# A gather, pair and rest schedule moved in a DLRM tower, with two of layer 1's split chunks made whole

## The diff under test

- Chunks 2 and 3 of layer 1 are no longer split: each is one f32 matmul on `pairs` instead of three f32r matmuls, and their `pairs_high` and `pairs_low` are not made.
- The gathers of the next tile that are started in a tile's first slabs are 12, over slabs 0 to 3, in place of 15 over slabs 0 to 5; the other 27 (before 24) come in slabs 7 to 15.
- The rest of a tile is loaded in 4 DMAs in place of 8, its rows of the four quarters interleaved; the loads stand ahead of the loads of quarter 0 on SyncE and not behind them. VectorE multiplies the rest after group 3 of slab 11 and not after group 9 of slab 10, and its high and low parts come later too. Its chunk is the last one used in a quarter. The very first quarter has its own small rest.
- The first pairs of a coming quarter, x1's copies and one fold step have other places.
- VectorE's loop over tiles 1 to 14 has `head_slot` 0, which places the head of the loop at the start of a fetch page.

```diff
@@ -28,7 +28,7 @@
 ONES, OTHERS = 2, 3
 CHUNKS = ONES * OTHERS
 CHUNK_SHIFTS = 3
-SPLIT = (2, 3, 4, 5)
+SPLIT = (4, 5)
 NS = len(SPLIT)
 SHIFTED = CHUNK_SHIFTS * FIELDS
 EXTRA = P - SHIFTED
@@ -75,15 +75,15 @@
 KEEP_AT = (1, 3, 4)
 LATER_AT = (3, 4)
 SOONER_AT = (3, 4)
-USE_ORDER = [0, 1, 2, 3, CHUNKS, 4, 5]
-PAIRS_AT = {(2, 1): (2, 0), (0, 1): (1, 1), (0, 3): (1, 2), (0, 6): (1, 3), (1, 1): (1, 4), (1, 3): (1, 5)}
-USE_AT = {(3, 7): (2, 0), (0, 6): (1, 1), (1, 4): (1, 2), (1, 6): (1, 3), (1, 8): (1, CHUNKS),
-          (2, 2): (1, 4), (2, 5): (1, 5)}
-HIGH_AT = {(0, 7): (1, 2), (1, 0): (1, 3), (1, 5): (1, 4), (1, 7): (1, 5)}
-LOW_AT = {(0, 9): (1, 2), (1, 1): (1, 3), (1, 6): (1, 4), (1, 9): (1, 5)}
-REST_AT = (2, 2, 9)
-REST_HIGH_AT = (2, 3, 4)
-REST_LOW_AT = (2, 3, 9)
+USE_ORDER = [0, 1, 2, 3, 4, 5, CHUNKS]
+PAIRS_AT = {(2, 9): (2, 0), (0, 1): (1, 1), (0, 3): (1, 2), (0, 6): (1, 3), (1, 1): (1, 4), (1, 3): (1, 5)}
+USE_AT = {(3, 7): (2, 0), (0, 6): (1, 1), (1, 4): (1, 2), (1, 6): (1, 3), (2, 2): (1, 4),
+          (2, 5): (1, 5), (2, 7): (1, CHUNKS)}
+HIGH_AT = {(1, 5): (1, 4), (1, 7): (1, 5)}
+LOW_AT = {(1, 6): (1, 4), (1, 9): (1, 5)}
+REST_AT = (2, 3, 3)
+REST_HIGH_AT = (2, 3, 7)
+REST_LOW_AT = (3, 0, 1)
 FIRST_REST_AT = (2, 3, 6)
 FIRST_REST_HIGH_AT = (3, 0, 0)
 FIRST_REST_LOW_AT = (3, 0, 3)
@@ -93,11 +93,11 @@
                   (3, 3): (2, 0)}
 FIRST_USE_AT = {(1, 2): (1, 2), (1, 4): (1, 3), (1, 6): (1, 4), (1, 8): (1, 5), (2, 0): (1, 0), (2, 2): (1, 1),
                 (2, 4): (1, CHUNKS)}
-FIRST_HIGH_AT = {(0, 5): (1, 2), (0, 8): (1, 3), (1, 2): (1, 4), (1, 5): (1, 5)}
-FIRST_LOW_AT = {(0, 9): (1, 2), (1, 1): (1, 3), (1, 3): (1, 4), (1, 6): (1, 5)}
-X1_AT = (2, 7)
-SPLIT_AT = (2, 9)
-FOLD_AT = {(0, 6): [1], (1, 6): [2], (2, 3): [3], (2, 6): [4], (3, 1): [5], (3, 3): [6], (3, 6): [7, 0]}
+FIRST_HIGH_AT = {(1, 2): (1, 4), (1, 5): (1, 5)}
+FIRST_LOW_AT = {(1, 3): (1, 4), (1, 6): (1, 5)}
+X1_AT = (2, 8)
+SPLIT_AT = (3, 1)
+FOLD_AT = {(0, 6): [1], (1, 6): [2], (2, 3): [3], (2, 6): [4], (2, 9): [5], (3, 3): [6], (3, 6): [7, 0]}
 P1_AT = (0, 9)
 P2_AT = (0, 3, 9)
 AHEAD = 3
@@ -114,9 +114,9 @@
 
 
 GATHER_SLAB = 7
-EARLY_SLABS = 6
-LATE_TABLES = 24
-FIRST_TABLES = 20
+EARLY_SLABS = 4
+LATE_TABLES = 27
+FIRST_TABLES = 24
 BLOCK_FIELDS = P // DIM
@@ -192,7 +192,7 @@
         rest_pairs = sb("rest_pairs", [P, QCOLS])
         rest_other = sb("rest_other", [P, QCOLS])
         pairs = sb("pairs", [P, CHUNKS, QCOLS])
-        pairs_high = sb("pairs_high", [P, NS, QCOLS], f32r)
+        pairs_high = sb("pairs_high", [P, BATCH // QCOLS, QCOLS], f32r)
         pairs_low = sb("pairs_low", [P, NS, QCOLS], f32r)
         w1_high = sb("w1_high", [P, NS, S1], f32r)
         w1_low = sb("w1_low", [P, NS, S1], f32r)
@@ -222,6 +222,8 @@
         ident = sb("ident", [P, P])
 
 
+        first_pairs = folded[0:REST, 0, 0:QCOLS]
+        first_other = folded[0:REST, 1, 0:QCOLS]
         wt1_dense = rest_other[0:DENSE, :]
         rest_bits = rest[:].bitcast(f32)
         rest_high_bits = rest_high[:].bitcast(f32)
@@ -342,7 +346,7 @@
         wt1_dense_loaded = sem("wt1_dense_loaded")
 
         USES = CHUNKS + 1
-        REST_LOADS = 16 * 2 * QUARTERS
+        REST_LOADS = 16 * 4
         REST_COPIES = 16 * 3
         TOP_LOADS = 6
@@ -368,12 +372,21 @@
         def spread_rest(eng):
 
             row = DIM * P
-            for q in range(QUARTERS):
-                rows_of = slice(REST * q, REST * q + REST_PAIRS)
+            half = QUARTERS * REST_HALF
+            for run, (_, _, field, partner, _, by) in enumerate(REST_RUNS):
+                rows_of = slice(half * run, half * (run + 1))
                 eng.dma_start(rest_pairs[rows_of, :],
-                              from_dram(q, 1, [3 * row, 2], [2 * row, REST_HALF])).then_inc(rest_spread, 16)
+                              from_dram(0, field, [by * row, REST_HALF], [QCOLS, QUARTERS])).then_inc(rest_spread, 16)
                 eng.dma_start(rest_other[rows_of, :],
-                              from_dram(q, REST_PARTNER, [0, 2], [2 * row, REST_HALF])).then_inc(rest_spread, 16)
+                              from_dram(0, partner, [by * row, REST_HALF], [QCOLS, QUARTERS])).then_inc(rest_spread, 16)
+
+        def spread_first_rest(eng):
+
+            row = DIM * P
+            eng.dma_start(first_pairs[0:REST_PAIRS, :],
+                          from_dram(0, 1, [3 * row, 2], [2 * row, REST_HALF])).then_inc(first_rest_spread, 16)
+            eng.dma_start(first_other[0:REST_PAIRS, :],
+                          from_dram(0, REST_PARTNER, [0, 2], [2 * row, REST_HALF])).then_inc(first_rest_spread, 16)
 
         def spread_other(eng, q, j):
@@ -500,7 +513,7 @@
                     sp.sem_inc(spread_begun)
                     sp.wait_ge(pairs_used, quarter * USES - 2 * USES + place(CHUNKS))
                     sp.sem_inc(spread_begun)
-                of = slice(REST * q, REST * (q + 1))
+                of = slice(q, P, QUARTERS)
                 sp.dma_start(rest_bits[0:REST, q % 2, :], rest_high_bits[of, :]).then_inc(rest_copied[q % 2], 16)
                 sp.dma_start(rest_bits[REST:2 * REST, q % 2, :], rest_high_bits[of, :]).then_inc(rest_copied[q % 2], 16)
                 sp.dma_start(rest_bits[2 * REST:REST_ROWS, q % 2, :], rest_low_bits[of, :]).then_inc(rest_copied[q % 2], 16)
@@ -508,22 +521,23 @@
             write_first_fields()
             sp.wait_ge(first_out, 16 * (BLOCKS_T - 2))
             sp.wait_ge(fields_out, 16 * OUT_DMAS)
-            sp.wait_ge(ones_made, 2)
+            sp.wait_ge(ones_made, 4)
             spread_fields(0, 0, nth=0)
+            spread_first_rest(sp)
+            spread_fields(0, 1, nth=1)
             spread_rest(sp)
-            spread_fields(0, 1, nth=1)
+            spread_fields(0, 2, nth=2)
             sp.wait_ge(rest_low_made, 1)
             copy_rest(0, 1, begun=True)
             copy_rest(0, 2, begun=True)
-            spread_fields(0, 2, nth=2)
             spread_fields(0, 3)
 
             sp.wait_ge(pairs_used, 2 * USES)
             copy_rest(0, 3, begun=True)
             wait_spread_read(0)
             write_fields(1)
+            load_rest(1)
             spread_fields(1, 0)
-            load_rest(1)
             spread_fields(1, 1)
             copy_rest(1, 0)
             copy_rest(1, 1)
@@ -540,8 +554,8 @@
                 else:
                     wait_spread_read(t)
                     write_fields(t + 1)
+                    load_rest(t + 1)
                     spread_fields(t + 1, 0)
-                    load_rest(t + 1)
                     spread_fields(t + 1, 1)
                     copy_rest(t + 1, 0)
                     copy_rest(t + 1, 1)
@@ -699,7 +713,6 @@
             nc.scalar.activation(w1_high[:], w1[:, SPLIT[0]:SPLIT[-1] + 1, :], ACT.Copy).then_inc(w1_high_made, 1)
             act.wait_ge(top_loaded, 16 * TOP_LOADS)
             keep_first_fields_t()
-            act.wait_ge(ones_made, 2)
             act.wait_ge(first_out, 16 * (BLOCKS_T - 2))
             act.wait_ge(fields_out, 16 * OUT_DMAS)
             spread_extra(act, 0)
@@ -708,8 +721,8 @@
             spread_other(act, 0, 0)
             for c in SPLIT:
                 make_pairs_high(c, 0, nth=0)
+            keep_x1(0, 0, nth=0)
             make_rest_high(0, first=True)
-            keep_x1(0, 0, nth=0)
 
             def make_top_high(name, piece):
@@ -1006,6 +1019,8 @@
                                             op=ALU.subtract).then_inc(h1_low_kept, 1)
 
 
+            nc.vector.memset(first_pairs, 1.0).then_inc(ones_made, 1)
+            nc.vector.memset(first_other, 1.0).then_inc(ones_made, 1)
             nc.vector.memset(rest_pairs[:], 1.0).then_inc(ones_made, 1)
             nc.vector.memset(rest_other[:], 1.0).then_inc(ones_made, 1)
@@ -1027,18 +1042,19 @@
                                     op=ALU.subtract).then_inc(w2_low_made, 1)
             make_pairs(0, 0, 2, nth=0)
             make_pairs(0, 0, 3, nth=0)
-            make_pairs_low(2, 0)
             make_pairs(0, 0, 4, nth=0)
-            make_pairs_low(3, 0)
             make_pairs(0, 0, 5, nth=0)
             make_pairs_low(4, 0)
             make_pairs_low(5, 0)
             make_pairs(0, 0, 0, nth=0)
             make_pairs(0, 0, 1, nth=0)
+            dve.wait_ge(first_rest_spread, 2 * 16)
+            nc.vector.tensor_tensor(out=first_pairs, in0=first_pairs, in1=first_other,
+                                    op=ALU.mult).then_inc(first_rest_made, 1)
+            dve.wait_ge(top_loaded, 16 * TOP_LOADS)
+            split_x1(0, 0, 0, nth=0)
             make_rest(0)
             make_rest_low(0, first=True)
-            dve.wait_ge(top_loaded, 16 * TOP_LOADS)
-            split_x1(0, 0, 0, nth=0)
 
             def tile(t, first=False, last=False):
                 dve.wait_ge(act_fields_copied, t * 2 + 1)
@@ -1098,7 +1114,8 @@
                                 keep_p2(t - 1)
 
             tile(0, first=True)
```

(14 more changed lines are left out.)

## What the kernel has to compute

```python
def _cin_layer(x0, xk, W, b):
    out = jnp.einsum('bhd,bmd,shm->bsd', xk, x0, W) + b[None, :, None]
    return jax.nn.relu(out)
e = jnp.stack([tbl_0[ids[:, 0]], ..., tbl_38[ids[:, 38]]], axis=1)   # (2048, 39, 16)
x1 = _cin_layer(e, e, W1, b1)          # W1 (128, 39, 39)
x2 = _cin_layer(e, x1, W2, b2)         # W2 (128, 128, 39)
z = jnp.concatenate([x1.sum(axis=-1), x2.sum(axis=-1)], axis=-1)
h = jnp.concatenate([z, dense_ctx], axis=1)
h = jnp.maximum(h @ W_top1 + b_top1, 0.0)
h = jnp.maximum(h @ W_top2 + b_top2, 0.0)
y = h @ W_top3
```

## Baseline

| what | before |
| --- | --- |
| time, median of 3 runs (lowest, highest) | 2493.28 us (2488.12, 2509.22) |
| the profiled execution's own time | 2504.86 us |
| its span | 2502.9 us |
| granted TensorE clock, mean | 0.945 |
| TensorE matmul busy | 2189.9 us, 87% |
| VectorE busy | 1945.5 us, 78% |
| ScalarE busy | 1892.6 us, 76% |
| GpSimd busy | 1214.2 us, 49% |
| `pairs_high` on ScalarE, x256 | mean 698 ns |
| `pairs_low` on VectorE, x256 | mean 682 ns |

### Its profile

One profiled execution on the slowest core, in us unless ns is written; L12 is line 12 of the kernel. 1 busy time (PEld: TensorE's weight loads), 2 busy tenths in 40 slices (PEclk: granted clock), 3 DMA queues, 4 the chain that ended last, 5 costly groups with the idle time before them and its releaser, 6 DMA issues.

```text
span 2502.9 us, 45164 instructions
## 1 busy us (share of the span) xinstructions
PE 2189.9 (87%) x9089; PEld 1741.8 (70%) x9089; DVE 1945.5 (78%) x5261; ACT 1892.6 (76%) x6628; POOL 1214.2 (49%) x1183
## 2 busy tenths in 40 slices
PE   0889989897998989979897997989899898998998
PEld 0677767676776767767676776767677676776776
DVE  1779878786887878778786887878788787877793
ACT  1778878786787778868786887778788777887794
POOL 7645454454545545444553555545454554544120
PEclk9999999899999989989998999999999999998999
DMA  3788787788778778767887878778778867877670
GB/s 102 161 170 170 159 168 147 160 175 165 145 160 171 153 162 178 157 144 155 170 170 154 169 155 171 139 166 176 161 158 159 184 139 165 178 157 147 135 147 17
DMA packets 173261, 389.31 MB, mean 156 GB/s; under 512 B 32066, under 2 KB 57474, under 8 KB 172882
## 3 DMA queue, kind: packets, MB, share of 16 engines
q0 software_dynamic: 94464, 273.82, 60.7%
q1 hardware_dynamic: 78160, 112.92, 15.2%
q10 hardware_dynamic: 434, 0.79, 0.1%
HBM read 98.91 MB, written 7.35 MB: 42 GB/s over the span
## 4 chain that ended last, share of the span: by engine, by line
PE 53%; DMA 16%; SPq 10%; issue 8%; DVE 5%; ACT 4%; POOL 3%; DVEq 1%; ACTq 0%; POOLq 0%
PE parts L1212 15%; PE parts L1214 14%; PE parts L1213 14%; DMA rest_other<-spread_from 11%; PE x_sum L1176 3%; DVE lanes L1067 3%; POOL rows L571 3%; ACT scaled L778 2%; DMA rows<-tbl,idx 2%; SPq L373 2%; SPq L375 2%; SPq L380 2%; DMA spread_from<-fields_t 2%; PE x_sum L1171 1%; PE x_sum L1173 1%
## 5 line engine op out<-in xcount | busy, mean ns | idle before, releaser
L1212 PE MATMUL parts<-w_high,x_high 128*128 128x512 f32 (+1 forms) x2560 | 1080.0, 422 | 237.7 <-DVE lanes L1067 175.0
L1067 DVE SCALAR_TENSOR_TENSOR lanes<-parts,act_fields,lanes 128x128 f32<-128x128 f32 x3328 | 949.7, 342 | 159.0 <-PE parts L1214 144.4
L778 ACT ACTIVATE scaled<-parts,act_fields 128x128 f32<-128x128 f32 x3072 | 880.6, 400 | 197.9 <-PE parts L1214 189.5
L1213 PE MATMUL parts<-w_low,x_high 128*128 128x512 f32 (+1 forms) x2560 | 1010.5, 395 | 2.8 <-issue 2.8
L1214 PE MATMUL parts<-w_high,x_low 128*128 128x512 f32 (+1 forms) x2560 | 1010.9, 395 | 0.0
L778 ACT ACTIVATE lanes<-parts,act_fields 128x128 f32<-128x128 f32 x3072 | 868.1, 416 | 126.7 <-PE parts L1214 110.5
L571 POOL DMA_INDIRECT rows<-tbl,idx x648 | 729.2, 1125 | 196.4 <-issue 190.1
L1212 PEld LDWEIGHTS parts<-w_high,x_high 128*128 128x128 f32 x2560 | 497.0, 194 | 386.5 <-DVE lanes L1067 199.6
L600 POOL DMA_DIRECT2D lanes<-scaled x256 | 246.5, 963 | 906.4 <-ACT scaled L778 878.5
L1213 PEld LDWEIGHTS parts<-w_low,x_high 128*128 128x128 f32 x2560 | 497.1, 194 | 125.3 <-issue 34.9
L1214 PEld LDWEIGHTS parts<-w_high,x_low 128*128 128x128 f32 x2560 | 494.9, 193 | 104.2 <-issue 3.0
(11 more groups left out here) (118 smaller groups left out, 947.2 us busy)
## 6 DMA issues: line engine op xcount, KB each, us to landing
lanes<-scaled POOLq DMA_DIRECT2D x256, 768.0 KB, 6.1
lanes<-lanes POOLq DMA_DIRECT2D x256, 256.0 KB, 7.9
other<-spread_from SPq DMA_DIRECT2D x189, 234.0 KB
one<-spread_from SPq DMA_DIRECT2D x128, 234.0 KB
rows<-tbl,idx POOLq DMA_INDIRECT x648, 2.3
rest<-rest_high SPq DMA_DIRECT2D x126, 64.0 KB, 6.8
other<-spread_from SPq DMA_DIRECT2D x63, 66.0 KB
rest<-rest_low SPq DMA_DIRECT2D x63, 64.0 KB, 7.8
```

The source lines that it names most:

```text
L778: last_one = nc.scalar.activation(into, parts[:, g % BANKS, S2 * j:S2 * (j + 1)], ACT.Copy, scale=act_fields[:, m, i:i + 1])
L1067: nc.vector.scalar_tensor_tensor(out=into, in0=part, scalar=scale, in1=into if made else b2_rows[:], op0=ALU.mult, op1=ALU.add).then_inc(t ...
L1212: nc.tensor.matmul(into, high, w2_high[:, w], start=True, stop=False)
L1213: nc.tensor.matmul(into, high, w2_low[:, w], start=False, stop=False)
```

## Forecast, written ahead of the run

TensorE was taken to bound the loop, losing handed-on waits: 18 us a tile removed, less 1.4 us for f32 chunks and 3 to 4 us for new waits, net 13 us over 15 tiles, 195 us, so 2300 us, range 2225 to 2390.

## Measured

Run time went down by 11.4%.

The changed kernel takes 2212.74 us (median of 4 runs, 2210.7 to 2213.09), the kernel before 2492.44 us beside it: a ratio of 0.8865, 95% interval 0.8824 to 0.8906, or 280 us less.

The account below looks back on a forecast made before the run.

Parts of the forecast that it names:

- three stops in each tile: TensorE waits handed on by VectorE and ScalarE; removing them, with about 4 us of clock, was to take 18 us a tile.
- VectorE's wait for the last load of the rest: VectorE sat 8.8 us a tile; fewer, earlier loads used later were to remove it, 8.9 us for TensorE.
- ScalarE's wait for the last gathers: ScalarE sat 4.8 us a tile before copying the fields; earlier gathers were to remove it, 3.9 us for TensorE.
- VectorE's wait at the head of its loop: VectorE's 4.1 us of issue a tile; counted as half gone, 1.4 us gained.
- allowance for new waits: 3 to 4 us a tile given back for DMA traffic in a shorter tile and quarter 0's loads behind the rest.
- the f32 chunks: On TensorE, 0.86 us a chunk against 0.69 us for three f32r passes; 8 chunks cost 1.4 us more a tile.
- The clock: Lower granted clock on TensorE behind the three stops, estimated at 5 us a tile, about 4 us credited.
- that relief: ScalarE and VectorE each lose 8 pieces of 0.7 us a tile, costing TensorE nothing but making catching up easier.

## Afterwards

### Why the prediction was wrong: the causes were right, the gain was sized too small

The main cause of the outcome: TensorE was kept from working by three stops in each tile, handed on by VectorE's wait for the last load of the rest, ScalarE's wait for the last gathers and VectorE's wait at the head of its loop. The change removed all three whole. TensorE's idle time in the loop went from 213.7 of 2070 us to 3.5 of 1800 us, and its mean granted clock from 0.945 to 0.998 over the execution. A tile now takes 129.2 us in place of 148.0 us. The prediction had these causes and summed them to 13 us a tile; 18.8 us were gained. What failed is the size of the sum, above all its allowance for new waits.

**Which stops bind.** The prediction named the last load of the rest, the last gathers and the issue time at VectorE's loop head. That was right. Undone in the changed kernel, the rest's loads and places brought back 162 us (2374.4 us) and the gathers 90 us (2302.6 us). The placing of the loop head alone, put into the kernel before, took 57 us from it (ratio 0.9775). The three sum to 309 us; the f32 chunks take 16 us of it back (2196.8 us with all four split). That leaves 293 us where 280 us were measured, so the parts very nearly add up.

**The allowance for new waits failed.** Of the 18 us a tile that it expected to be removed, the prediction gave 3 to 4 us back to waits that the crowded DMA and the later loads of quarter 0 would bring. No run or row showed such a wait, and none came: TensorE stood still for 3.5 us over 1800 us, 0.25 us a tile of 129.2 us, although the mean busy share of the DMA engines rose from 0.80 to 0.90. This is the largest part of the miss, some 50 us over 15 tiles. A busy share says how much is moved, not who is late: between 140 and 1940 us VectorE waited for no load of the pairs, before or after. The first product of a quarter's pairs was moved back from group 1 to group 9 of its slab; whether it had to be, no run tells.

**The wait at the loop's head was half counted.** The prediction kept half of the 2.8 us that this stop cost TensorE as lost, 1.4 us a tile or some 21 us in all. The stop went whole. With the placing alone, put into the kernel before, TensorE's waits for VectorE fell from 175.0 to 132.4 us over the execution. The wait hung on where the head of that one program stood: with the placing taken out, the changed kernel took 2207.5 us, no more than with it, and its tiles have no such wait either. The Trainium skill, "Runtime: NRT & Kernel Launch", Instruction fetch mechanics, states that a taken branch to a target outside the current two-page window forces a fetch of the target's page before execution goes on. The issue time that went when only the head was moved (56.1 to 10.6 us on VectorE) fits that for the kernel before; the traces show no fetch itself, and why the changed kernel's loop does without the wait, unplaced, stays open.

**The clock was sized about right.** The prediction estimated 5 us a tile and credited 4. Of the 18.8 us a tile gained, 15.0 us are stops (213.7 us over 14.0 tiles less 0.25 us), and the f32 chunks cost 1.4 us; about 5.2 us are left over for the clock, by difference. So the estimate was good, and what was credited was some 1.2 us a tile too little. How it looks behind one stop, in the kernel before, TensorE's timeline (start, duration, line):

```profile
1212.17 0.39 PE L1213 MATMUL parts<-w_low,x_high 128*128 128x512 f32 x1
1212.39 0.39 PE L1214 MATMUL parts<-w_high,x_low 128*128 128x512 f32 x1
1221.71 0.79 PE L1212 MATMUL parts<-w_high,x_high 128*128 128x512 f32 x1 [8.93 <-DVE lanes L1067]
...
1222.73 0.63 PE L1214 MATMUL parts<-w_high,x_low 128*128 128x512 f32 x1
1223.16 0.63 PE L1212 MATMUL parts<-w_high,x_high 128*128 128x512 f32 x1
...
1227.93 0.40 PE L1213 MATMUL parts<-w_low,x_high 128*128 128x512 f32 x1
1228.16 0.40 PE L1214 MATMUL parts<-w_high,x_low 128*128 128x512 f32 x1
```

Matmuls of these shapes start 0.23 us apart ahead of the stop and from 1226.9 us on, and 0.43 us apart between: the lower level, 1.2 GHz, for about 5 us behind the stop, of which about half is lost. The Trainium skill, "TensorE: Matmul & The Clock Gate", Part 1, names these two levels and says that how busy the array has been decides between them; these rows agree.

**The f32 chunks.** Forecast as 1.4 us a tile more on TensorE, measured as 1.4 us (129.2 us a tile against 127.8 us with all four chunks split again). Relieving VectorE and ScalarE of 8 pieces a tile each bought nothing: with all four chunks split again the kernel took 2196.8 us, 16 us less than with the whole change. The prediction called that relief slack and was right; that part of the change costs time and saves none.

**How the rest's wait went.** The prediction named fewer loads, an earlier issue and a later use as one thing. Each half is enough by itself: with four loads left behind quarter 0's and multiplied early the kernel took 2222.6 us, with eight loads at the new places 2220.0 us, and only with eight loads behind 2374.4 us. Behind quarter 0's, four loads have the data there at least 8.4 us sooner than eight in the mean, 2.9 us of it in issue time on SyncE. Whether the earlier loads or the later product counts more in the new places was not parted.

**Outside the marks.** The prediction summed 15 tiles of 13 us and nothing else. ScalarE's 15 copies of the fields bound 14 tiles; the rest of the execution gave 29 us of the 292 us between the spans, where the fifteenth tile was to give 13 us. 6.4 us are ahead of the first copy, and 22.4 us behind the last one, where one more round of the stops fell (9.3 us of VectorE for the rest, 4.8 us of ScalarE for the gathers, 5.5 us of issue on VectorE): TensorE stood still for 27.3 of 292.9 us there before and for 9.4 of 270.5 us after.

### What to carry to other kernels

Where an engine is near its limit and stops for a few named waits, sum the stops and the half-rate time behind each, and subtract for new waits only where a row shows a transfer that will be late; here a DMA share of 0.84 was no such row. A loop whose first instruction waits for "issue" once a round may be mended by where its head stands, and another body may not need it, so it is checked in each build. Two remedies for one wait are to be judged by taking out both, since taking out either one can show almost nothing.

### What was not expected of the hardware

Where a loop's head stands was worth 2.3% of a kernel of 2.5 ms (2497.6 to 2440.2 us; 1.8% to 2.7% by the interval), and 3.3 to 4.4 us of issue time in each of 12 rounds on one engine, which left 0.44 us at most behind the first round. The same bytes in eight loads of 36 KB in place of four of 72 KB reached VectorE at least 8.4 us later in the mean, and only 2.9 us of that is time of issue. DMA engines at a mean busy share of 0.97 over a stretch of 32 us did not hold up TensorE in the changed kernel, busy for 32.00 of 32.00 us, nor VectorE or ScalarE; only GpSimd waited for a transfer there, 4.0 us:

```profile
1076.00:1108.00 32.00, 32.00 (x136) 24.87 (x135) 29.53 (x82) 28.05 (x102) 21.69 (x21) 1.00 0.97 207
```
